# Products that nobody reads, issued on TensorE in the last rounds and ahead of the first expert tile of an audio tower

**Profile.** The page is one execution under the profiler, slowest core; times in us unless marked ns, Lnnn a source line. Parts: engine busy times, 40 slices in busy tenths (PEclk is TensorE's granted clock), DMA queues, the critical chain, the costliest instruction groups (busy, mean ns, idle before and its releaser), DMA issues.

```text
span 1921.0 us, 33537 instructions
## 1 busy us (share of the span) xinstructions
PE 1647.4 (86%) x10733; PEld 1250.7 (65%) x10733; DVE 1475.9 (77%) x2760; ACT 1220.4 (64%) x3205; POOL 770.9 (40%) x755
## 2 busy tenths in 40 slices
PE   1477989989999899999999877763999999999996
PEld 1243665666656666566566565542999999999885
DVE  3777788888888888888888743324998888899994
ACT  1134777778777776876787756543656665666661
POOL 0001023232341342332333222113577777777775
PEclk9689999999999999999999978656999999999998
DMA  4000011011110110110110000254677766766660
GB/s 111 24 18 11 23 37 44 33 45 35 39 47 25 39 47 25 39 47 33 37 41 26 23 32 21 70 164 137 169 166 161 182 156 151 181 159 153 162 150 1
DMA packets 123810, 147.19 MB, mean 77 GB/s; under 512 B 23025, under 2 KB 102370, under 8 KB 123746
## 3 DMA queue, kind: packets, MB, share of 16 engines
q1 hardware_dynamic: 90240, 114.08, 19.5%
q0 software_dynamic: 28608, 29.93, 8.4%
q10 hardware_dynamic: 4898, 2.37, 0.5%
HBM read 94.63 MB, written 48.14 MB: 74 GB/s over the span
## 4 chain that ended last, share of the span: by engine, by line
PE 68%; DVE 14%; ACT 7%; issue 6%; POOL 2%; another core or an unknown queue 1%; DMA 1%; ACTq 0%; SPq 0%; DVEq 0%; POOLq 0%
PE ps L820 12%; PE ps L833 9%; PE ps L595 7%; PE ps L496 5%; PE ps L670 5%; PE ps L835 4%; PE ps L582 3%; PE ps L483 3%; PE ps L500 3%; PE ps L699 2%; PE ps L686 2%; PE ps L628 2%; PE ps L616 2%; PE ps L587 2%; PE ps L801 2%
## 5 line engine op out<-in xcount | busy, mean ns | idle before, releaser
L1218 POOL DMA_INDIRECT out<-ey,etoken x156 | 277.4, 1778 | 156.8 <-DMA out<-ey,etoken 58.1
L959 ACT ACTIVATE probs<-ps,nmax 128x128 f32<-128x128 f32 x768 | 270.3, 386 | 48.7 <-DVE nmax L1433 45.9
L833 PE MATMUL ps<-w_hl,h_hi 128*128 128x384 f32 x936 | 274.3, 364 | 3.9 <-DVE ey L1669 3.8
L1097 ACT ACTIVATE h_full<-ps,eb 128x512 f32<-128x512 f32 x234 | 167.5, 716 | 161.5 <-PE ps L820 161.4
L835 PE MATMUL ps<-w_hl,h_lo 128*128 128x192 f32 x936 | 235.5, 252 | 0.0
L1433 DVE TENSOR_REDUCE nmax<-ps 128x6 f32<-128x768 f32 x128 | 121.4, 949 | 119.1 <-PE ps L670 86.3
L833 PEld LDWEIGHTS ps<-w_hl,h_hi 128*128 128x128 f32 x936 | 177.3, 189 | 5.4 <-issue 5.4
L835 PEld LDWEIGHTS ps<-w_hl,h_lo 128*128 128x128 f32 x936 | 180.4, 193 | 0.0
L959 ACT ACTIVATION_READ_ACCUMULATOR probs<-ps,nmax 128x1 f32 x768 | 174.4, 227 | 0.0
L1208 POOL TENSOR_TENSOR w_lo<-w_raw,w_hi 128x1536 fp32r<-128x1536 f32 x39 | 157.5, 4037 | 36.0 <-ACT w_hi L1078 36.0
L1098 ACT ACTIVATE h_hi<-ps,eb 128x512 fp32r<-128x512 f32 x234 | 168.7, 721 | 0.0
(11 more groups left out here) (249 smaller groups left out, 3878.5 us busy)
## 6 DMA issues: line engine op xcount, KB each, us to landing
w_raw<-in_L_ffn_w SPq DMA_DIRECT2D x39, 576.0 KB, 4.7
ex<-expert_rows_in SPq DMA_DIRECT2D x39, 528.0 KB, 5.4
w_raw<-in_L_ffn_w SPq DMA_DIRECT2D x39, 384.0 KB
w_raw<-in_L_ffn_w SPq DMA_DIRECT2D x78, 192.0 KB
xt<-in_x SPq DMA_DIRECT2D x16, 768.0 KB, 4.5
expert_rows_in<-xt SPq DMA_DIRECT2D x17, 528.0 KB
hA_kept<-hA SPq DMA_DIRECT2D x16, 384.0 KB
out<-resC SPq DMA_DIRECT2D x16, 384.0 KB, 2.6
```

Source lines behind the costliest of these rows:

```text
L833: nc.tensor.matmul(ps[:, 4 + s, 0:2 * C], h_hi[b][:, m, q], w2_hl[b][:, m, :], start=(m == 0), stop=False)
L959: last = nc.scalar.activation(probs[:, t % 2, HJ * c + j, :], ps[:, 4 + j, c * P:(c + 1) * P], ACT.Exp, bias=nmax[:, t, j, c:c + 1], accum ...
L1097: nc.scalar.activation(h_full[:, m, :], ps[:, m % 4, :], ACT.Gelu, bias=eb1[u][:, m:m + 1])
L1218: nc.gpsimd.indirect_dma_start(total, bass.IndirectOffsetOnAxis(ap=etoken[u][:, s:s + 1], axis=0), ey[b][:, s, :], None, bounds_check=NB * ...
```

**Timings so far.**

| what | value |
|---|---|
| measured, median of 3 runs | 1908.88 us (1908.26 to 1910.49) |
| profiled execution, its own time / its span | 1922.8 us / 1921.0 us |
| busy share of the span | PE 86%, PEld 65%, DVE 77%, ACT 64%, POOL 40% |
| mean granted TensorE clock | 0.929 |
| chain of waits that ended last | PE 68%, DVE 14%, ACT 7%, issue 6%, POOL 2%, DMA 1% |
| starts of rounds 16, 17, 18, 19 on TensorE | about 1097.5, 1168.9, 1238.1, 1297.0 us |

**Computes.**

```python
h = tok(x, w)                                    # softmax-weighted pooling of pairs
h = h + attn0(layernorm(h), ...)                 # RWKV time mix: a scan along the tokens
h = h + ffn0(layernorm(h), ...)                  # 192 -> 768 -> 192, gelu
h = h + attn1(layernorm(h), ...)                 # 12 heads of 16, softmax over the query axis
n = layernorm(h)                                 # experts: top 2 of 8, 192 -> 768 -> 192, gelu
top_w, top_i = top_k(softmax(n @ router.T), 2)
for e in range(8):
    h = h + w_e * (gelu(n @ w1[e] + b1[e]) @ w2[e] + b2[e])
```

**Modification.**

`dense(n)` issues `n` products of 128x128 by 128x512 in f32, of weights by weights, into bank 0, with no wait and no signal of their own. In the unrolled rounds from 16 on it is called at seven places, ten products in each of rounds 16, 17 and 18, and two in round 19. After the last round, 56 products of the identity with itself (128x128 by 128x128, f32) go to bank 0 as well.

```diff
+            def dense(n):
+                for _ in range(n):
+                    nc.tensor.matmul(ps[:, 0, :], w_up[:, 0, 0:P], w_up[:, 1, 0:N], start=True, stop=True)
+
             def round_(i):
                 gn, ga, gb, gc, gr, gs = stages(i)
+                late = isinstance(i, int) and i >= NG
+                if late and gs is not None: dense(2)
                 if gs is not None: r_places(gs)
                 if gc is not None: b_mlp_up(gc, 4)
                 if gc is not None: b_mlp_up(gc, 5)
+                if late and gr is not None: dense(1)
                 if gr is not None: c_keys(gr, gs)
...
                 if gr is not None: c_values(gr, 0, gc)
+                if late and gr is not None: dense(1)
                 if gr is not None: c_scores(gr, 2, 0)
...
                 if ga is not None: a_k(ga)
+                if late and gr is not None: dense(3)
                 if gr is not None: c_values(gr, 1, gc)
...
                 if gb is not None: b_mlp_up(gb, 0)
+                if late and gr is not None: dense(2)
                 if gr is not None: r_transposes(gr, gc)
                 if gb is not None: b_mlp_up(gb, 1)
+                if late and gr is not None: dense(1)
                 if gr is not None: r_logits(gr)
...
             pe.wait_ge(S["slots_ready"], NG)
             counts(NG)
+            for _ in range(56):
+                nc.tensor.matmul(ps[:, 0, 0:P], ident[:, :], ident[:, :], start=True, stop=True)
```

**Effect.** The edit hardly moved the run time (-0.23%).

| what | before | with the change |
|---|---|---|
| 12 runs each: median (lowest to highest) | 1908.91 us (1908.10 to 1917.08) | 1907.31 us (1899.87 to 1909.36) |
| mean of the 12 runs | 1910.05 us | 1905.77 us |
| ratio of the runs, 95% interval | 1 | 0.9977 (0.9967 to 0.9986) |
| profiled execution / its span | 1922.8 / 1921.0 us | 1902.8 / 1901.0 us |
| busy share: PE, DVE, ACT | 86%, 77%, 64% | 88%, 77%, 64% |

The kernel is 0.23% faster: 4.4 us by the ratio (2.7 to 6.3), which the means agree with (0.9978). The medians are only 1.6 us apart, because the 12 runs with the change lie in two clusters, four from 1899.9 to 1903.2 us and eight from 1906.1 to 1909.4 us. The calls of `dense` stand at six places of a round, not seven: two, one, one, three, two and one products.

What follows compares the result with a forecast made beforehand. In the last rounds TensorE alternates between waits and short stretches on the chain, many at the lower clock. Gains of 6, 5 and 2.5 us against a cost of 7.5 us make -6 us, so 1903 us, range 1891 to 1914.

Steps and rivals of the forecast that it cites:

- The tails of rounds 17 and 18 give back 6 us: Router's products (3.68 us in round 17 against 2.04 in round 16), with transposes and keys around them, give back 6 us.
- The stretches behind the long waits give back 5 us: Work behind the waits of 7.07 and 2.63 us, some 12 us each at the low clock: 5 us for all.
- The reason given for idle time after the fillers: In the longer wait, 7.07 us, idle time remains after the fillers, so 5 us was counted for all these stretches.
- The fillers where TensorE does not wait cost 7.5 us: Starts of rounds 16 and 17 and ahead of round 16's router: about eight fillers push the chain out by 7.5 us.
- The 56 products speed up the first expert tile by 2.5 us: They fit the 22.90 us wait; first transposes fall from 1.97 towards 1.03 us, with the first up-projection 2.5 us.
- The way to a slower end that the prediction feared: Clock falls after each filler, fillers at 1.2 GHz overrun short waits: 1916 us; chance of slower by over 0.2%: 0.22.

**Why the prediction came close in sum, and which of its steps failed.**

The forecast was 1903 us, 5.9 us faster; by the ratio the change brought 4.4 us (2.7 to 6.3). The main cause of the gain is the clock of TensorE in the rounds 16 to 18: the products in those rounds alone gave the whole of it (0.9971 of before, 0.9959 to 0.9983), and the 56 ahead of the first expert tile alone gave nothing (1.0005, 0.9994 to 1.0016). What kept it small is that 9 of the 32 products in the rounds (the fillers) stand where TensorE had hardly anything to wait for: without these 9 the kernel took 0.9951 of before (0.9935 to 0.9966), about 5 us less than with them. Three more, one in each of rounds 16 to 18, lie on the chain for 2.0 us each; no run leaves these out.

Length in us of each stretch of TensorE's timeline, from three executions: with the 56 products alone, so with the old rounds; with the whole change; with the change less those 9 products. "Values" runs from the first product of probabilities by values to the end of the attention's output projections, in round 18 to the start of the last of them. The two fillers at the head of rounds 18 and 19 are counted in the tail ahead of them:

| stretch | old rounds | change | less the 9 |
|---|---|---|---|
| round 16, start to values | 23.65 | 25.66 | 23.66 |
| round 16, values | 22.67 | 20.00 | 20.38 |
| round 16, tail | 19.54 | 21.30 | 19.54 |
| round 17, start to values | 23.82 | 25.59 | 23.82 |
| round 17, values | 22.09 | 21.54 | 19.54 |
| round 17, tail | 19.36 | 17.53 | 18.00 |
| round 18, start to values | 17.76 | 15.88 | 15.81 |
| round 18, values | 20.58 | 19.61 | 21.15 |
| round 18, tail | 15.50 | 14.14 | 14.88 |
| round 19, wait for the first rows | 24.77 | 24.70 | 24.52 |
| sum | 209.74 | 205.95 | 201.30 |

The sums differ by 3.8 and 8.4 us, in the order and about the size of the measured gains. The clock shows in the windows of the values in rounds 16 and 17 and of the start of round 18 (start:end, us, busy time and instructions of PE, PEld, DVE, ACT, POOL; granted clock, DMA share, GB/s), first with the old rounds, then with the change:

```profile
1125.98:1148.65 22.67, 19.50 (x172) 15.65 (x173) 8.32 (x23) 16.29 (x77) 7.51 (x10) 0.56 0.12 43
...
1192.01:1214.10 22.09, 18.92 (x172) 15.08 (x173) 6.92 (x15) 15.29 (x74) 5.77 (x6) 0.58 0.12 44
...
1233.46:1251.22 17.76, 11.40 (x76) 8.91 (x76) 7.73 (x18) 10.86 (x47) 8.48 (x11) 0.50 0.80 266
```

```profile
1123.13:1143.13 20.00, 17.69 (x179) 11.98 (x180) 8.10 (x23) 15.59 (x77) 7.41 (x10) 0.88 0.14 49
...
1190.02:1211.56 21.54, 19.93 (x180) 13.31 (x181) 6.70 (x15) 14.89 (x74) 5.76 (x6) 0.78 0.13 45
...
1229.09:1244.97 15.88, 9.02 (x79) 6.35 (x77) 7.45 (x18) 10.70 (x48) 8.47 (x11) 0.82 0.77 255
```

The clock rises from 0.50 to 0.58 up to 0.78 to 0.88, and DVE, ACT and POOL have the same work in both. The Trainium skill, on the page TensorE: Matmul & The Clock Gate, section "What's actually happening", says that the lower level is the default and that activity releases it; these windows agree in so far as the added products raised it, though TensorE was busy for 19.50 of the 22.67 us at 0.56 already.

Point by point:

- *The tails of rounds 17 and 18 give back 6 us.* Right in mechanism, a little large: the tail of round 17, the start of round 18 and its tail gave 1.8 + 1.9 + 1.4 = 5.1 us. The router of round 17 took 2.04 us instead of 3.68.
- *The stretches behind the long waits give back 5 us.* In rounds 17 and 18, whose waits the prediction names, the stretch of the values gave 0.6 and 1.0 us, and in round 16, which it does not name, 2.7: 4.2 us in sum. But the sum hides a cost that the prediction put at nothing. From the second products by values on, behind the wait, the work took 4.3, 3.7 and 3.0 us less in rounds 16, 17 and 18, in sum 11.0; from the first to the second it took 1.6, 3.2 and 2.0 us more, in sum 6.8. There a single filler stands behind the first products by values, where TensorE did not wait. It ran at the lower clock, 2.08 us against 1.02, and lies on the chain with the change in each of the three rounds; round 18 as an example, where the columns are start, us and what, and L733 is the filler:

```profile
1244.97 1.92 PE ps L686 x24
1246.89 2.01 PE ps L733 x2
1248.89 1.61 PE ps L670 x18
```

The reason given for idle time after the fillers was wrong too: the wait of 7.07 us stood only in the profiled execution of before, and is 2.64 us with the old rounds in an ordinary one. The three fillers there took 4.07 us, 2.74 in the other two rounds, and left at most 0.7 us idle, and the products behind took 1.07 instead of 1.92 us. Once TensorE is fast, ScalarE's softmax ends last. In the chain with the change two score blocks' exponentials stand ahead of the third output projection in the values of round 18, and TensorE waits 2.1 us for them, with the old rounds 0.5:

```profile
1255.60 0.89 PE ps L670 x12
1256.51 0.97 DVE nmax L1450
1257.51 4.29 ACT probs L976 x24
1262.13 0.92 PE ps L699 x4
```

- *The fillers where TensorE does not wait cost 7.5 us.* The mechanism was right and the size too large for the places it names. They are nine products, not eight, and they lengthened the starts of rounds 16 and 17 and the tail of round 16 by 2.0 + 1.8 + 1.8 = 5.5 us; waits of 0.65 and 0.60 us in these stretches, which the prediction took as none, took up part.
- *The 56 products speed up the first expert tile by 2.5 us.* This step failed altogether. The prediction checked that they fit into the wait, not that they fill it. They took 12.75 us, the rows came 10.5 us after the last of them, and the transposes took 1.97 us as before. The tile took 13.43 us from its transposes to the next, against 13.44 with the products in the rounds and without the 56. The price was wrong too: with 96 products, which left 0.38 us idle, the transposes took 1.09 us and the tile 12.39, a gain of only 1.0 us, since TensorE then waits 2.64 us for the split of the rows, and the up-projection begins slow in any case. In the time of the whole kernel that gain could not be told apart (0.9965, 0.9951 to 0.9980, against 0.9977).

The missing 2.5 us of the tile and about 1.7 us too much for the other gains were offset in part by about 2 us too much for the cost, so the sum came closer than its terms: that is luck.

The way to a slower end that the prediction feared, fillers at 1.2 GHz that overrun short waits and a clock that falls again, came in part: the single fillers ran at 1.2 GHz throughout, and the three of round 17 in part. But the products behind the three fillers took 1.07 us in all three rounds, so the gain outweighed it.

What stays open: why the 12 runs with the change fall into two clusters some 6 us apart. The lower one has the higher mean clock (0.954 to 0.958 against 0.949 to 0.951). The moment at which the clock rises varies: one filler of three products behind the same work took 4.07 us in one execution and 2.74 in another, but the 4.07 belong to a run of the lower cluster. The traces show a larger chance ahead of the change: round 15, which has the same program in all kernels, took 67.9 us at a clock of 0.97 in three of the six executions, the one with the change among them, and 72.0 to 73.5 us at 0.91 to 0.93 in the other three. Whether that makes the clusters was not tested. Single stretches of the table also differ by chance, by up to 2.0 us between the change and the kernel less the 9 where both have the same fillers.

**What to carry to other kernels.**

Idle time of TensorE that lay ahead of work on the chain cost twice here, once as a wait and once because the work behind it ran at the lower clock (24 products in 1.92 us instead of 1.07). Products that nobody reads were free only inside that wait, and of use only where they reached up to its end: behind 10.5 us of idle time the expert tile's transposes took 1.97 us, behind 0.38 us 1.09. So size each one by the wait of its own place: where the timeline shows no idle time, leave it out (nine of them cost about 5 us here), and where the wait is long, fill it to the end, or the clock falls again. Look for the fillers in the chain of the new kernel: each one that stands there is a cost, to be weighed against what it gives the work behind it. And look whether the profiled execution is an ordinary one before a wait in it is used as a budget: here the wait of 7.07 us was a chance of that execution, which lay 13.9 us above the median.

**What the runs showed of the hardware.**

The clock did not outlast the idle time ahead of the first expert tile. With the change, the window of the 56 products has the full clock, the 4 us behind them 0.75, and the rest of the wait 0.50:

```profile
1280.19:1293.00 12.81, 12.75 (x113) 12.56 (x113) 4.50 (x18) 0.00 (x0) 7.85 (x8) 1.00 0.24 86
1293.00:1297.00 4.00, 0.00 (x0) 0.00 (x0) 0.00 (x0) 0.00 (x0) 0.00 (x0) 0.75 0.59 167
1297.00:1303.42 6.42, 0.00 (x1) 0.00 (x1) 0.00 (x0) 1.48 (x1) 3.34 (x1) 0.50 0.87 278
```

A product of the identity with itself, 128 columns in f32, took 12.75 / 56 = 0.23 us at that clock. In one execution of the kernel before, VectorE and ScalarE stood still for 19.7 and 3.4 us in the unrolled rounds behind something that its profile cannot name; five other traces of the same programs on those engines show no such line. And the same program of round 15 took 67.9 us in three executions and 72.0 to 73.5 in three others, with a mean granted clock of 0.97 and of 0.91 to 0.93.
